# The key epsilon of a linear attention moved from a pass over the keys into extra columns and biases

## What was changed

The tile of the keys gets two more columns per pair of heads (PW = 130 for 128). Column 128 of each pair holds the epsilon, written once at the start. The pass that adds the epsilon is gone in all batches, and so are the first batch's extra products and its sum of the values. The context product reads 129 columns, so that its last output column is the epsilon times the sum of the values; ScalarE copies that column out and adds it as a bias when it copies the context, now in two halves. The sums of keys get N times the epsilon as a bias in their copy. The views of kp elsewhere are rewritten for rows of 130.

```diff
...
 EPS_K = 1e-4
+PW = P + 2
 N_CONST = 11
...
         mhalf = sb("mhalf", [P, TT])
-        epsk_c = sb("epsk_c", [P, 1])
-        eps4_c = sb("eps4_c", [P, 1])
+        epsn_c = sb("epsn_c", [P, 1])
+        vsum = sb("vsum", [P, G])
         headmask = sb("headmask", [P, 32])
...
         ksum = sq[:].rearrange("p a b d -> p (a b d)")
+        ksum_s = ksum.rearrange("p (s x) -> p s x", x=P)
         dgk = sb("dgk", [P, TT, H])
...
         kbias = sb("kbias", [P, TT, H])
-        kp = sb("kp", [P, TT, H * M])
+        kpe = sb("kp", [P, TT, PAIRS, PW])
+        kp = kpe[:, :, :, 0:P]
         qe = sb("qe", [P, TT, H * M])
...
-        kp_f, qe_f, qp_f = (a[:].rearrange("p a b -> p (a b)") for a in (kp, qe, qp))
+        kp_f = kpe[:].rearrange("p t s x -> p (t s x)")[:, 0:TT * H * M]
+        qe_f, qp_f = (a[:].rearrange("p a b -> p (a b)") for a in (qe, qp))
         S, gt, eq, gin, ein, place = (kp_f[:, k * SEGW:(k + 1) * SEGW] for k in range(6))
...
                 act.wait_ge(x_ready, i * X_JOBS + J_XK + t // 2 + 1)
-                nc.scalar.activation(kp[:, t, :].rearrange("p (a b) -> p a b", a=4), features_of(t), ACT.Copy).then_inc(xk_ready, 1)
+                nc.scalar.activation(kp[:, t].rearrange("p (a k) x -> p a k x", a=4), features_of(t).rearrange("p a (k x) -> p a k x", x=P), ACT.Copy).then_inc(xk_ready, 1)
...
                 act.wait_ge(a_ready, i * A_JOBS + J_CTX + n + 1)
-                nc.scalar.activation(cs[:, n, :], pA[n][:, 0:G * P], ACT.Copy).then_inc(cs_ready, 1)
+                if n:
+                    nc.scalar.activation(cs[:, 1, :], pA[1][:, 0:G * P], ACT.Identity, bias=epsn_c[:, 0:1]).then_inc(cs_ready, 1)
+                else:
+                    wide = pA[0][:, 0:G * PW].rearrange("p (g x) -> p g x", x=PW)
+                    nc.scalar.activation(vsum[:].unsqueeze(2), wide[:, :, P:P + 1], ACT.Copy).then_inc(vsum_ready, 1)
+                    act.wait_ge(vsum_ready, i + 1)
+                    for g in range(G):
+                        ins = nc.scalar.activation(cs[:, 0, g * P:(g + 1) * P], wide[:, g, 0:P], ACT.Identity, bias=vsum[:, g:g + 1])
+                    ins.then_inc(cs_ready, 1)
...
                 act.wait_ge(ks_ready, i * TT + t + 1)
-                nc.scalar.activation(kp[:, t, :], kp[:, t, :], ACT.Exp).then_inc(kp_ready if is_first(i) else ke_ready, 1)
-
-            def eps_k(i, t):
-                act.wait_ge(ke_ready, (i - 1) * TT + t + 1)
-                nc.scalar.activation(kp[:, t, :], kp[:, t, :], ACT.Identity, bias=epsk_c[:, 0:1]).then_inc(kp_ready, 1)
+                nc.scalar.activation(kp[:, t], kp[:, t], ACT.Exp).then_inc(kp_ready, 1)
...
                         exp_k(i, t)
-                        eps_k(i, t)
                     q_tops(i)
...
                         exp_k(i, t)
-                        eps_k(i, t)
                     exp_q(i, 0)
...
             nc.gpsimd.memset(mhalf[:], -0.5).then_inc(const_ready, 1)
-            nc.gpsimd.memset(epsk_c[:], EPS_K).then_inc(const_ready, 1)
-            nc.gpsimd.memset(eps4_c[:], N // P * EPS_K).then_inc(const_ready, 1)
+            nc.gpsimd.memset(kpe[:, :, :, P:PW], EPS_K).then_inc(const_ready, 1)
+            nc.gpsimd.memset(epsn_c[:], N * EPS_K).then_inc(const_ready, 1)
             nc.gpsimd.memset(mxp, 0.0).then_inc(const_ready, 1)
...
                     shift(0, 1, nx)
-
-                    pool.wait_ge(v_ready, 2)
-                    halves = v.rearrange("p (k a) d -> p k (a d)", k=2)
-                    nc.gpsimd.tensor_tensor(vsum[:], halves[:, 0], halves[:, 1], ALU.add).then_inc(vsum_ready, 1)
-                    pool.wait_ge(vsum_ready, 1)
-                    nc.gpsimd.tensor_tensor(vsum[:, 0:D], vsum[:, 0:D], vsum[:, D:2 * D], ALU.add).then_inc(vsum_ready, 1)
                 if i is not None:
...
                             pool.wait_ge(ksum_ready, i * (TT - 1) + t - 1)
-                        nc.gpsimd.tensor_tensor(ksum, kp[:, 0, :] if t == 1 else ksum, kp[:, t, :], ALU.add).then_inc(ksum_ready, 1)
+                        nc.gpsimd.tensor_tensor(ksum_s, kp[:, 0] if t == 1 else ksum_s, kp[:, t], ALU.add).then_inc(ksum_ready, 1)
                 if u is not None:
...
                 dve.wait_ge(xk_ready, i * TT + t + 1)
-                nc.vector.tensor_reduce(mxk[:, t, :], kp[:, t, :].rearrange("p (h m) -> p h m", m=M), AX_X,
+                nc.vector.tensor_reduce(mxk[:, t, :].rearrange("p (s h) -> p s h", h=2), kp[:, t].rearrange("p s (h m) -> p s h m", m=M), AX_X,
                                         ALU.max).then_inc(kmx_ready, 1)
...
             def k_sub(i, t):
-                kt = kp[:, t, :].rearrange("p (h m) -> p h m", m=M)
-                nc.vector.tensor_tensor(kt, kt, kbias[:, t, :].unsqueeze(2).to_broadcast([P, H, M]), ALU.subtract).then_inc(ks_ready, 1)
+                kt = kp[:, t].rearrange("p s (h m) -> p s h m", m=M)
+                by_head = kbias[:, t, :].rearrange("p (s h) -> p s h", h=2).unsqueeze(3).to_broadcast([P, PAIRS, 2, M])
+                nc.vector.tensor_tensor(kt, kt, by_head, ALU.subtract).then_inc(ks_ready, 1)
...
                         dve.wait_ge(ksum_ready, t - 1)
-                    nc.vector.tensor_tensor(ksum, kp[:, 0, :] if t == 1 else ksum, kp[:, t, :], ALU.add).then_inc(ksum_ready, 1)
+                    nc.vector.tensor_tensor(ksum_s, kp[:, 0] if t == 1 else ksum_s, kp[:, t], ALU.add).then_inc(ksum_ready, 1)
                 rest_of_x(1)
...
                     s = slot_a(i, J_CTX)
-                    steps = [(v[:, t], kp[:, t]) for t in range(TT)] + ([(vsum[:, 0:D], None)] if is_first(i) else [])
-                    eps = epsk_c[:, 0:1].to_broadcast([P, P])
+                    first_batch(const_ready, N_CONST)
                     for g in range(G):
-                        for t, (v_, k_) in enumerate(steps):
-                            if g == 0 and k_ is None:
-                                pe.wait_ge(vsum_ready, 2)
-                            elif g == 0:
+                        for t in range(TT):
+                            if g == 0:
                                 pe.wait_ge(kp_ready, i * TT + t + 1)
...
                                 pair = 4 * g + q
-                                ins = nc.tensor.matmul(s[32 * q:32 * q + 32, g * P:(g + 1) * P], v_[:, 32 * pair:32 * pair + 32],
-                                                       eps if k_ is None else k_[:, tok(place_of(pair))], start=(t == 0),
-                                                       stop=(t == len(steps) - 1), tile_position=(0, 32 * q))
+                                ins = nc.tensor.matmul(s[32 * q:32 * q + 32, g * PW:g * PW + P + 1], v[:, t, 32 * pair:32 * pair + 32],
+                                                       kpe[:, t, place_of(pair), 0:P + 1], start=(t == 0), stop=(t == TT - 1),
+                                                       tile_position=(0, 32 * q))
                     ins.then_inc(a_ready, 1)
...
                     s = slot_a(i, J_KSUM)
-                    eps = eps4_c[:, 0:1].to_broadcast([P, P])
                     for g in range(G):
...
                             dst = s[32 * q:32 * q + 32, g * P:(g + 1) * P]
-                            ins = nc.tensor.matmul(dst, ones32[:], ksum[:, tok(place_of(pair))], start=True, stop=not is_first(i),
+                            ins = nc.tensor.matmul(dst, ones32[:], ksum[:, tok(place_of(pair))], start=True, stop=True,
                                                    tile_position=(0, 32 * q))
-                            if is_first(i):
-                                ins = nc.tensor.matmul(dst, ones32[:], eps, start=False, stop=True, tile_position=(0, 32 * q))
                     ins.then_inc(a_ready, 1)
...
```

More of the change, by code:

```diff
@@ L191, in build @@
         cs = sb("cs", [P, 2, G * P])
-        vsum = cs[:].rearrange("p n x -> p (n x)")
         cdbd = sb("cdbd", [P, 2 * PAIRS, 32])
@@ L329, in build @@
         kbias_ready = sem("kbias_ready")
-        ksum_ready, ks_ready, ke_ready, kp_ready = sem("ksum_ready"), sem("ks_ready"), sem("ke_ready"), sem("kp_ready")
+        ksum_ready, ks_ready, kp_ready = sem("ksum_ready"), sem("ks_ready"), sem("kp_ready")
         qsq_ready, ql_ready, qmx_ready, mxT_ready, qp_ready = sem("qsq_ready"), sem("ql_ready"), sem("qmx_ready"), sem("mxT_ready"), sem("qp_ready")
```

## The program it belongs to

```python
def softmax_kernel(x, proj, is_query):
    ...
    return ratio * (jnp.exp(xp - diag - stab) + EPS_K)      # EPS_K = 0.0001

q = split(video @ Wq.T + bq)                                # 8 batches, 512 tokens, 16 heads of 16
k = split(video @ Wk.T + bk)
v = split(video @ Wv.T + bv)
qp = softmax_kernel(q, proj, is_query=True)                 # 64 features per head
kp = softmax_kernel(k, proj, is_query=False)
k_sum = jnp.sum(kp, axis=2)
denom = jnp.einsum('bhnm,bhm->bhn', qp, k_sum)
ctx = jnp.einsum('bhnm,bhnd->bhmd', kp, v)
out = jnp.einsum('bhnm,bhmd->bhnd', qp, ctx) / denom[..., None]
attn = out.transpose(0, 2, 1, 3).reshape(b, n, d) @ Wo.T + bo
...
```

## Where the time went without the edit

| | |
|---|---|
| time, median of 3 runs | 793.9 us (793.23 to 794.2) |
| span of the profiled execution | 792.5 us |
| TensorE busy | 731.3 us (92%) |
| VectorE busy | 618.3 us (78%) |
| ScalarE busy | 470.0 us (59%) |
| GpSimd busy | 372.2 us (47%) |
| one batch, 170 to 224 us: TensorE, VectorE, ScalarE, GpSimd | 54.00, 45.31, 38.63, 29.57 us |

### Profiler output for the unedited kernel

The page is one execution under the profiler, slowest core; times in us unless marked ns, Lnnn a source line. Parts: engine busy times, 40 slices in busy tenths (PEclk is TensorE's granted clock), DMA queues, the critical chain, the costliest instruction groups (busy, mean ns, idle before and its releaser), DMA issues. The chain is left out here.

```text
span 792.5 us, 16189 instructions
## 1 busy us (share of the span) xinstructions
PE 731.3 (92%) x6012; PEld 597.2 (75%) x6012; DVE 618.3 (78%) x1298; ACT 470.0 (59%) x749; POOL 372.2 (47%) x358
## 2 busy tenths in 40 slices
PE   8999999999999999999999979985899999999950
PEld 7867768778778778778778658875788889998850
DVE  5877678888888888788788696888858777777683
ACT  4656747767867867857857734464145544455470
POOL 4364407517517517517617512501337666445663
PEclk9999999999999999999999999989699999999985
DMA  8100010011011011011011011150256664556593
GB/s 249 33 2 2 1 54 2 27 54 56 28 54 54 26 53 54 26 53 54 26 53 30 28 57 52 57 194 0 70 178 168 159 153 99 122 152 167 117 276 118
DMA packets 51184, 62.60 MB, mean 79 GB/s; under 512 B 9408, under 2 KB 44992, under 8 KB 51136
## 3 DMA queue, kind: packets, MB, share of 16 engines
q1 hardware_dynamic: 44016, 49.74, 19.3%
q0 software_dynamic: 6864, 12.19, 8.0%
q10 hardware_dynamic: 256, 0.03, 0.0%
HBM read 40.85 MB, written 21.10 MB: 78 GB/s over the span
## 5 line engine op out<-in xcount | busy, mean ns | idle before, releaser
L2157 PE MATMUL pF<-w,h 128*128 128x256 f32 x448 | 109.8, 386 | 0.0
L2157 PEld LDWEIGHTS pF<-w,h 128*128 128x128 f32 x448 | 80.7, 190 | 17.6 <-issue 8.6
L1128 POOL DMA_INDIRECT kp<-row_scratch,idx_g x32 | 42.4, 1325 | 76.7 <-DVE idx_g L1829 52.8
L893 ACT ACTIVATE h<-pX,b1cur 128x512 f32<-128x512 f32 x64 | 44.1, 691 | 55.9 <-DVE b1cur L1929 41.5
L982 POOL TENSOR_SCALAR ve<-mv 128x4 f32<-128x4 f32 x36 | 8.5, 237 | 141.4 <-DVE mv L1205 140.5
L2607 PE MATMUL pX<-w_lo,h_hi 128*128 128x256 f32 x256 | 73.9, 289 | 0.8 <-issue 0.8
L2607 PE MATMUL pX<-w_hi,h_lo 128*128 128x256 f32 x256 | 72.4, 283 | 0.0
L2607 PE MATMUL pX<-w_hi,h_hi 128*128 128x256 f32 x256 | 72.4, 283 | 0.0
L1136 POOL DMA_INDIRECT acc_scratch<-qp,idx_s x28 | 56.6, 2021 | 21.7 <-DVE qp L1866 16.8
L1887 DVE TENSOR_TENSOR h_lo<-h,h_hi 128x512 fp32r<-128x512 f32 x64 | 42.8, 690 | 25.9 <-ACT h_hi L885 25.9
L1305 DVE RECIPROCAL den<-den 128x512 f32<-128x512 f32 x14 | 46.9, 3348 | 7.4 <-ACT den L541 7.4
(11 more groups left out here) (434 smaller groups left out, 2171.9 us busy)
## 6 DMA issues: line engine op xcount, KB each, us to landing
kp<-fc1T SPq DMA_DIRECT2D x8, 1024.0 KB, 7.1
w<-fc2T SPq DMA_DIRECT2D x8, 1024.0 KB, 8.1
xin<-video SPq DMA_DIRECT2D x7, 512.0 KB, 3.8
x<-video SPq DMA_DIRECT2D x7, 512.0 KB, 4.5
out<-x SPq DMA_DIRECT2D x7, 512.0 KB, 3.0
acc_scratch<-xf SPq DMA_DIRECT2D x7, 512.0 KB, 2.9
row_scratch<-y SPq DMA_DIRECT2D x7, 512.0 KB, 3.0
kp<-acc_scratch SPq DMA_DIRECT2D x4, 512.0 KB, 5.7
```

The source lines that it names most:

```text
L893: nc.scalar.activation(h[:, n, :], pM[n % M_SLOTS], ACT.Gelu_apprx_tanh, bias=b1cur[:, n:n + 1]).then_inc(he_ready, 1)
L1128: pool.indirect_dma_start(xg[:, g, :], None, row_d, bass.IndirectOffsetOnAxis(ap=idx_g[:, g:g + 1], axis=0)).then_inc(gathered, 16)
L2157: ins = nc.tensor.matmul(pF[m][:, half * D:(half + 1) * D], h[:, k, tok(2 * m + half)], w2[:, k, :], start=(k == 0), stop=(k == FC - 1))
```

## Timing with the edit

Slower: a run takes 0.51% more time than it did.

The changed kernel took 798.26 us (median of 4 runs, 796.57 to 798.68), the kernel before beside it 793.76 us (793.23 to 794.2). The ratio is 1.0051, with a 95% interval of 1.0036 to 1.0067: slower by 4.5 us, where 793.4 us and no measurable change were forecast. Runs of one kernel scatter by some us (the kernel before from 792.0 to 796.0 us in 26 runs), and much of that lies behind the batches: from the last context product to the end the six traces of this case take 343.9 to 345.9 us, whichever way the adds lie.

A forecast was written before the change was run, and what follows sets the result against it. TensorE was taken to bound the steady batches. Saving 0.45 us in the first batch, adding 0.1 us for the wider product, and perhaps winning a few tenths from gaps gave 793.4 us, range 792.0 to 794.8 us.

The forecast's parts named there:

- TensorE bounds the later batches: Steady batches: TensorE busy 54.00 of 54 us, in list order; time won only where its own instructions or real waits go.
- the removed ScalarE time: Later batches: four epsilon passes of 1.15 us each go, 28 in all, about 32 us of ScalarE time.
- The 0.33 us ahead of the context product: Gap at 211.87 to 212.21 us, put down to the last pass by the trace; taken as issue, counted as nothing.
- The adds on GpSimd: Adds of the keys can start and end earlier; TensorE, reaching their product at 217.15 us, does not wait: nothing counted.
- The two small copies more on ScalarE: Context copy: at most 0.8 us more, hidden in ScalarE's 1.59 us idle before its next exponential.
- 129 columns: Context product on TensorE: one column over 128 adds 1/128 of 1.96 us, 0.1 us over eight batches.
- twice the product's time: Context product: odd width and 520-byte output spacing double its 1.96 us, total 809.6 us; slower in all given 0.09.
- The first batch saves 0.45 us on TensorE: First batch: two epsilon products of 0.22 us each go, behind the sums of keys, ahead of the second query features.
- The context's two extra products: First batch: about 0.22 us each, ending ahead of the sums of keys, which wait for VectorE until 43.92 us: nothing saved.

The follow-up runs named there:

- a fill of 0.95 us: Changed kernel, GpSimd's first add of each later batch replaced by a four-column add and a fill that reads nothing from SBUF: 794.39 us, ratio 1.0004.

## Review

### Why the prediction was wrong

The main cause of the measured 4.5 us: with the epsilon pass gone, GpSimd's first add of the exponentiated keys starts ahead of VectorE's late pair of subtractions instead of 1.8 us behind its start. (VectorE subtracts the stabilizer from a batch's four groups of keys in two pairs; the late one is that of the last two groups.) The pair reads two operands from SBUF as the add does, and it stands still while the add runs. The pair takes 4.0 us for 2.35, in each of seven batches, and the rest of the query maxima behind it keeps TensorE, the engine that bounds the loop, waiting 0.83 us for 0.33. A batch takes 59.18 us for 58.66. With a single wait that held the adds back until VectorE was past the pair, everything else of the change kept, the kernel took 793.70 us against 793.69 of the kernel before. With the pass left out for two of the four groups in the kernel before, so in the old layout, the pair took 4.00 us, a batch 59.11 us, and the kernel 799.30 us in the median of five runs between 795.12 and 799.93. The lengthened batches account for some 3.6 us, 0.52 us in each of seven; the rest of the 4.5 is within the scatter of the runs.

Step by step:

- **TensorE bounds the later batches, and the removed ScalarE time, some 32 us, gains nothing there.** Right: ScalarE lost 25.3 us of busy time, and even with the adds held back a batch took 58.73 us for 58.66. With plain copies put back in place of the passes it took 58.73 us too and the kernel 794.67 us, so the ScalarE time was free in both directions. The length of a batch was given as 54 us and is 58.66; TensorE is busy for all but 0.03 us of it, so nothing hangs on that.
- **The 0.33 us ahead of the context product is issue, not a wait for the pass.** Right: with the pass gone it stays 0.33 us, now put down to issue.
- **The adds on GpSimd start and end earlier, and TensorE doesn't wait for them.** This is the step that failed. What it says of the adds is true, and it put the effect of their move at nothing: I asked only who waits for the adds, not what runs beside them when they move. It cost the pair some 1.6 us and TensorE 0.5 us in each of seven batches. The trace of before had both signs: the first add took 2.78 us where it began 0.55 us ahead of the end of the subtractions, and the same instruction takes 2.35 us when it starts first; and a VectorE sum of the same size, x<-x,z, took 2.80 us where it began 1.07 us into that add, and takes 1.21 us when it starts ahead of it. So either engine held the other up, by who came first; in the new order the loser lay on TensorE's path. The Trainium skill, in "SBUF — State Buffer", section "Who interferes with whom", says that a VectorE instruction with two SBUF inputs contends with a GpSimd instruction that reads SBUF, not with one that only writes it. The same page of the Trainium skill, in its section "Summary: rules for kernel authors", says that of such two the second one to issue is blocked until the first finishes. The traces agree: a pair that starts 0.55 us into an add ends 2.22 us after the add's end, and a pair that starts 0.42 us into a fill of 0.95 us keeps its 2.35 us.
- **The two small copies more on ScalarE are hidden.** Right: ScalarE still idles 1.15 us before its next exponential, where it idled 1.59 us.
- **129 columns cost 0.1 us in all, and twice the product's time is not borne out.** Right: the product takes 1.97 us for 1.96.
- **The first batch saves 0.45 us on TensorE.** Right: from the start of the sums of keys to the second query features it is 0.57 us for 1.05. The context's two extra products were worth nothing, as said: from its start to the sums of keys it is 2.92 us for 2.97. The saving did not show in the total, because a term was missing: the copy of the sums of keys with a bias takes 0.47 us for 0.38, and TensorE waits for it, 0.47 us for 0.39 ahead of turning the context. That is 0.08 us a batch, about 0.5 us over seven; with the adds held back a batch still took 58.73 us for 58.66. The two terms cancel: from the first batch's context product to the last it is 405.92 us with the adds held back (446.81 - 40.89) and 405.76 before (446.80 - 41.04). That the bias lengthens the copy is read from these two durations; no run took the bias alone out.

### What to carry to other kernels

Where a change takes work off an engine that isn't the bottleneck, find everything that this work released, move each of those to its new start in the old timeline, and look at what it then lies beside; for GpSimd and VectorE, whether both read SBUF and which now starts first. A row whose duration varies between instances of the same instruction (here 2.35 against 2.78 us) can mark such a meeting before anything is changed. When two engines must meet, let the one that nobody waits for come second: one wait on it cost nothing here and was worth 4.6 us (793.70 against 798.26).

### What the runs showed of the hardware

- A VectorE subtraction with two SBUF inputs that comes 0.55 us after the start of a GpSimd add stands still until about the add's end: 4.0 us for two, with 2.35 us when the same pair comes first or runs beside a GpSimd fill. When VectorE comes first it is the add that is longer, 2.78 and 3.21 us for 2.35. A VectorE sum of the same size with two SBUF inputs, started 1.07 us into an add, took 2.80 us for 1.21.
- A VectorE instruction that takes one of its two inputs from PSUM (mxT_lo) was not held: it took 0.68 us inside a GpSimd add that ran from 207.20 to 209.98 us, and 0.68 us with no add beside it.
- The same copy of 128 x 256 from PSUM on ScalarE took 0.38 us plain and 0.47 us with a bias by partition.
- Rows of 130 instead of 128 elements in SBUF, an output every 520 bytes in PSUM and an odd width of 129 columns cost no measurable time: the first pair of subtractions is 2.36 us in either layout, the product 1.97 us for 1.96.
- GpSimd's second and third adds of a batch (sq<-sq,kp), where VectorE left them alone, took 2.18 to 2.21 us in the four kernels with rows of 130 elements and 2.37 to 2.39 us in the two with rows of 128. Why wasn't looked for.
